# Two conditioned transformer layers: the first norm of a tile turned one step sooner, and the mask of one group added by VectorE

## What was changed

For tiles 2 to 31 (numbered through both layers) the turning of the normed tokens moves from step `u` for tile `u + 1` to the end of step `u` for tile `u + 2`: TensorE turns them ahead of `values`, into banks A0 and A1, and the low parts of y are written at the end of the step. The first product of queries and keys takes the place in TensorE's order where the turning stood. The load of `x_in` goes to the head of the step in the DMA queue, and the statistics and the norm move ahead within the step. In layer 1, for group 3, the product that adds the mask row is left out; VectorE adds the row from SBUF as it moves the scores to `exps`, and takes the maximum and subtracts there.

```diff
+        MASKED = (3,)
+        NMASK = 2 * len(MASKED)
...
+        def y_soon(u):
+            return known(u) and u < 1
+        def y_bank(tile, pair):
+            return (A[0], B[1] if known(tile) and tile < 2 else A[1])[pair]
...
 # GpSimd, step
+                if n is not None and b is not None:
+                    first_rstd(u + 2)
                 if a == 1:
                     rotated(u + 1, 0)
...
 # ScalarE, step
-                if a is not None:
+                if y_soon(u):
                     first_high(u + 1, 0)
                 if b is not None:
                     second_norm(u, 0)
-                if a is not None:
+                if y_soon(u):
                     first_high(u + 1, 1)
...
                     exponential(u, 3, 1)
+                if n is not None and b is not None and a == 1:
+                    first_norm(u + 2)
+                    first_columns(u + 2, n)
...
-                if n is not None:
+                if n is not None and b is None:
                     first_norm(u + 2)
                     first_columns(u + 2, n)
+                elif n is not None:
+                    first_high(u + 2, 0)
+                    first_high(u + 2, 1)
...
 # TensorE: scores
-                await_(pe, s_sub, upto(u, 2 * G, 2 * g + b - 1))
+                if g > 0:
+                    pe.wait_ge(*scores_taken(u, layer, g - 1, b))
+                else:
+                    await_(pe, *scores_taken(u - 1, 0 if known(u) and u == NT else layer, G - 1, b))
+                if g == 0 and a is not None and not y_soon(u):
+                    pe.wait_ge(y_lo, upto(u + 1, 2, b + 1))
...
-                    if layer == 1:
+                    if layer == 1 and g not in MASKED:
                         row = mrow[:, s].rearrange("p (o s) -> p o s", o=1).to_broadcast([P, NJ, S])
                         ins = nc.tensor.matmul(dst, mean_w[:, :], row, start=False, stop=True)
 # TensorE, step
                     project(u, 0)
-                if a is not None:
+                if a is not None and y_soon(u):
                     first_turn(u + 1, 0, b)
                     first_turn(u + 1, 1, b)
+                elif a is not None:
+                    queries_keys(u + 1, a, 0, b)
...
                     turn_probs(u, 3, 1, a)
+                if n is not None and b is not None:
+                    first_turn(u + 2, 0, n)
+                    first_turn(u + 2, 1, n)
                 if a is not None:
                     values(u + 1, a, 0, b)
...
 # VectorE
+            def mask(u, g, b):
+                s = slice((2 * g + b) * S, (2 * g + b + 1) * S)
                 dve.wait_ge(pe_s, upto(u, 2 * G, 2 * g + b + 1))
+                await_(dve, pe_pt, upto(u, 2 * G, 2 * g + b - 1))
+                if b == 0:
+                    dve.wait_ge(mrow_in, upto(u - NT, 16, 16))
+                nc.vector.tensor_tensor(by_head(exps[:, b, :]), by_head(A[b][:, :]),
+                                        mrow[:, s].bitcast(F32).rearrange("p (o s) -> p o s", o=1).to_broadcast([P, 8, S]),
+                                        ALU.add).then_inc(s_masked, 1)
+            def maximum(u, layer, g, b):
+                if layer == 1 and g in MASKED:
+                    mask(u, g, b)
+                    dve.wait_ge(s_masked, upto(u - NT, NMASK, masked_units(g, b)))
+                    src = exps[:, b, :]
+                else:
+                    dve.wait_ge(pe_s, upto(u, 2 * G, 2 * g + b + 1))
+                    src = A[b][:, :]
+                nc.vector.tensor_reduce(mx[:, b, :], by_head(src), AX.X, ALU.max).then_inc(s_max, 1)
...
 # VectorE, step
-                if a is not None:
+                if y_soon(u):
                     y_scale(u + 1, 0)
...
+                if n is not None and b is not None:
+                    first_statistics(u + 2)
...
                     second_aggregate(u, 2)
-                if n is not None:
+                if n is not None and b is None:
                     first_statistics(u + 2)
                     first_aggregate(u + 2)
+                elif n is not None:
+                    for pair in range(2):
+                        y_scale(u + 2, pair)
+                        y_shift(u + 2, pair)
...
                     second_aggregate(u, 3)
+                if n is not None and b is not None:
+                    y_low(u + 2, 0)
+                    y_low(u + 2, 1)
```

More of the change, by code:

```diff
@@ L199, in build @@
         pe_v, v_moved, v_ones = sem("pe_v"), sem("v_moved"), sem("v_ones")
-        pe_s, s_max, s_sub, s_exp = sem("pe_s"), sem("s_max"), sem("s_sub"), sem("s_exp")
+        pe_s, s_masked, s_max, s_sub, s_exp = sem("pe_s"), sem("s_masked"), sem("s_max"), sem("s_sub"), sem("s_exp")
         pe_pt, pt_moved = sem("pe_pt"), sem("pt_moved")
@@ L271, in qk_bank @@
             return (A + B)[i]
-        def y_bank(pair):
-            return (A[0], B[1])[pair]
+        def y_soon(u):
+            return known(u) and u < 1
+        def y_bank(tile, pair):
+            return (A[0], B[1] if known(tile) and tile < 2 else A[1])[pair]
         def pair_of(buf, pair):
@@ L289, in head_rows, with masked_units, scores_taken @@
             return E[:, 0:2 * P].rearrange("p (b x q) -> p b x q", b=2, x=NX)[:, :, x, :]
+        def masked_units(g, b):
+            return 2 * sum(m < g for m in MASKED) + (b + 1 if g in MASKED else 0)
+        def scores_taken(tile, layer, g, b):
+            if layer == 1 and g in MASKED:
+                return s_masked, upto(tile - NT, NMASK, masked_units(g, b))
+            return s_sub, upto(tile, 2 * G, 2 * g + b + 1)
         def chunk_taken(tile, layer, i):
@@ L474, in gated_bias, with next_x @@
                       .then_inc(gbias2_in, 16)
+            def next_x(u, n):
+                wait_apart(sp, sp_passed, (pe_yt, upto(u + 1, 2, 2)))
+                if n == 1:
+                    wait_apart(sp, sp_passed, (x_stored, upto(u + 2 - NT, 16, 16)))
+                sp.dma_start(x_in, tokens_of(u + 2, n)).then_inc(x_loaded, 16)
             def step(u, n, a, b, c, p):
+                if n is not None and not y_soon(u):
+                    next_x(u, n)
                 if b == 0 and not (known(u) and u == 0):
@@ L506, in step @@
                     sp.dma_start(x1m, x1b).then_inc(x1_moved, 16)
-                if n is not None:
[L508 to L511, removed]
+                if n is not None and y_soon(u):
+                    next_x(u, n)
                 if b == 0 and not (known(u) and u == 0):
@@ L529, in step @@
                         ff_load(3, 1)
-                    wait_apart(sp, sp_passed, (pe_s, upto(u + 1, 2 * G, 0)))
+                    wait_apart(sp, sp_passed, (pe_s, upto(u + 1, 2 * G, 0)), (s_masked, upto(u + 1 - NT, NMASK, 0)))
                     sp.dma_start(mrow[:, :].bitcast(F32), mask_tiles[u + 1 - NT].partition_broadcast(P))\
@@ L777, in first_high @@
                 await_(act, pe_v, upto(tile, 2, 0))
-                nc.scalar.copy(pair_of(yb[0], pair), y_bank(pair)[:, :].rearrange("p (c n) -> p c n", c=KC)).then_inc(y_hi, 1)
+                nc.scalar.copy(pair_of(yb[0], pair), y_bank(tile, pair)[:, :].rearrange("p (c n) -> p c n", c=KC)).then_inc(y_hi, 1)
             def second_high(tile, pair):
@@ L911, in step @@
                     high_piece(2, 0, 2)
+                if known(u) and u == NT - 2:
+                    act.wait_ge(mod_done, 32)
+                if n is not None and b is not None and a == 0:
+                    first_norm(u + 2)
+                    first_columns(u + 2, n)
                 if a == 1:
@@ L971, in step @@
                     high_piece(2, 1, 2)
-                if known(u) and u == NT - 2:
-                    act.wait_ge(mod_done, 32)
-                if n is not None:
+                if n is not None and b is None:
                     first_norm(u + 2)
                     first_columns(u + 2, n)
+                elif n is not None:
+                    first_high(u + 2, 0)
+                    first_high(u + 2, 1)
                 if known(u) and u == 0:
@@ L1044, in first_turn @@
                 pe.wait_ge(xn_ready, upto(tile, G, 2 * pair + 2))
-                if attn is not None:
-                    pe.wait_ge(*((s_sub, upto(tile - 1, 2 * G, 5)), (pv_norm, upto(tile - 1, 2 * G, 4)))[pair])
+                if attn is not None and known(tile) and tile < 2:
+                    pe.wait_ge(*(scores_taken(tile - 1, attn, 2, 0), (pv_norm, upto(tile - 1, 2 * G, 4)))[pair])
+                elif attn is not None:
+                    pe.wait_ge(s_sub, upto(tile - 2, 2 * G, 7 + pair))
                 for c in range(KC):
                     for g in range(2):
-                        ins = nc.tensor.transpose(y_bank(pair)[:, (2 * c + g) * P:(2 * c + g + 1) * P],
+                        ins = nc.tensor.transpose(y_bank(tile, pair)[:, (2 * c + g) * P:(2 * c + g + 1) * P],
```

(75 more changed lines are left out.)

## The computation

```python
# layer 0
y = _layernorm(x, ln1_g, ln1_b) * (1.0 + gamma1[:, None, :]) + beta1[:, None, :]
x = x + _attention(y, qkv_w, qkv_b, proj_w, proj_b) * alpha1[:, None, :]
z = _layernorm(x, ln2_g, ln2_b) * (1.0 + gamma2[:, None, :]) + beta2[:, None, :]
x = x + (gelu(z @ fc1_w + fc1_b) @ fc2_w + fc2_b) * alpha2[:, None, :]
# layer 1
h = _ada_norm(x, cond, ln1_g, ln1_b, ada1_w, ada1_b)
q, k, v = _split_heads(h @ wq + bq), _split_heads(h @ wk + bk), _split_heads(h @ wv + bv)
q, k = _apply_rotary(q, sin, cos), _apply_rotary(k, sin, cos)
scores = einsum('bhqd,bhkd->bhqk', q, k) / np.sqrt(HD)
scores = jnp.where(attn_mask[:, None, None, :], scores, -jnp.inf)
attn = jax.nn.softmax(scores, axis=-1)
...
```

## Baseline

| what | value |
|---|---|
| time, median of 3 runs | 1839.49 us (1836.41 to 1839.64) |
| profiled execution: its own time / span | 1836.52 us / 1834.7 us |
| busy in the span: TensorE, weight load, VectorE, ScalarE, GpSimd | 1782.2, 1632.8, 1245.4, 1229.0, 850.6 us |
| TensorE busy, 250 to 850 us (layer 0) | 593.64 of 600 us |
| TensorE busy, 1100 to 1700 us (layer 1) | 596.38 of 600 us |
| VectorE busy, the same two stretches | 417.10 and 407.25 of 600 us |
| granted TensorE clock, the same two stretches | 1.00 and 1.00 |

### One profiled run, no edit

One profiled execution on the slowest core, in us unless ns is written; L12 is line 12 of the kernel. 1 busy time (PEld: TensorE's weight loads), 2 busy tenths in 40 slices (PEclk: granted clock), 3 DMA queues, 4 the chain that ended last, 5 costly groups with the idle time before them and its releaser, 6 DMA issues.

```text
span 1834.7 us, 41549 instructions
## 1 busy us (share of the span) xinstructions
PE 1782.2 (97%) x12623; PEld 1632.8 (89%) x12623; DVE 1245.4 (68%) x2985; ACT 1229.0 (67%) x2265; POOL 850.6 (46%) x1036
## 2 busy tenths in 40 slices
PE   7799999999999999999999999999999999999998
PEld 6688999888989888999899999999999999999986
DVE  6777776677676667676687666676766776766751
ACT  4466766766766766777667767667767666767663
POOL 2233434333433433433645556555566555566544
PEclk9899999999999999999999999999999999999999
DMA  6545435445535444554353333333333333332321
GB/s 168 145 111 127 126 90 127 103 114 126 126 97 121 109 109 126 129 134 114 111 161 99 110 85 98 108 97 103 92 102 91 105 101 105 89 110 86 97 72 35
DMA packets 331147, 199.94 MB, mean 109 GB/s; under 512 B 161090, under 2 KB 315716, under 8 KB 331076
## 3 DMA queue, kind: packets, MB, share of 16 engines
q1 hardware_dynamic: 331076, 199.06, 41.0%
HBM read 80.98 MB, written 17.33 MB: 54 GB/s over the span
## 4 chain that ended last, share of the span: by engine, by line
PE 67%; DVE 12%; issue 8%; POOL 5%; SPq 3%; ACT 2%; DMA 2%; POOLq 0%; DVEq 0%; ACTq 0%
PE D L1186 15%; PE C L995 15%; PE B L1142 7%; PE B L995 7%; PE A L1109 6%; PE A L995 5%; PE B L1128 4%; PE E L995 3%; DVE mx L1462 3%; POOL q_flat L657 2%; POOL h_lo L611 2%; PE A L1114 2%; DVE o_sb L1486 1%; DVE exps L1468 1%; DMA rotation<-rotation 1%
## 5 line engine op out<-in xcount | busy, mean ns | idle before, releaser
L611 POOL TENSOR_TENSOR h_lo<-hact,h_hi 128x512 fp32r<-128x512 f32 x256 | 330.7, 1292 | 234.9 <-ACT h_hi L818 221.7
L1186 PE MATMUL D<-wgt_hi,h_hi 128*128 128x256 f32 x1024 | 263.6, 290 | 0.0
L827 ACT COPY probs_turned<-B 128x512 f32<-128x512 f32 x256 | 149.1, 583 | 169.0 <-PE B L1128 169.0
L1109 PE MATMUL A<-k_pad,q_pad 128*128 128x256 f32 x1536 | 256.3, 294 | 5.3 <-DMA q_pad<-q_flat 2.4
L1186 PE MATMUL D<-wgt_lo,h_hi 128*128 128x256 f32 x1024 | 255.7, 282 | 0.0
L1142 PE MATMUL B<-v_blocks,probs_turned 128*128 128x68 f32 x2048 | 254.0, 271 | 1.2 <-ACT probs_turned L827 1.2
L1142 PEld LDWEIGHTS B<-v_blocks,probs_turned 128*128 128x128 f32 x2048 | 248.3, 192 | 6.3 <-ACT probs_turned L827 2.3
L813 ACT ACTIVATE hact<-C,b_col 128x512 f32<-128x512 f32 x256 | 175.7, 686 | 82.7 <-PE C L995 80.4
L1462 DVE TENSOR_REDUCE mx<-A 128x8 f32<-128x512 f32 x256 | 174.3, 681 | 70.5 <-PE A L1114 42.9
L1109 PEld LDWEIGHTS A<-k_pad,q_pad 128*128 128x128 f32 x1536 | 211.2, 191 | 9.5 <-issue 3.2
L822 ACT ACTIVATE exps<-exps 128x512 f32<-128x512 f32 x256 | 161.5, 632 | 86.2 <-DVE exps L1468 83.9
(11 more groups left out here) (141 smaller groups left out, 3869.0 us busy)
## 6 DMA issues: line engine op xcount, KB each, us to landing
k_pad<-k_flat SPq DMA_DIRECT2D x512, 64.0 KB, 2.1
q_pad<-q_flat SPq DMA_DIRECT2D x256, 128.0 KB, 2.3
gates<-gates SPq DMA_DIRECT2D x64, 256.0 KB, 4.4
x_bias<-x_bias SPq DMA_DIRECT2D x32, 512.0 KB, 3.3
rotation<-rotation SPq DMA_DIRECT2D x256, 64.0 KB, 1.9
x_in<-in_x SPq DMA_DIRECT2D x16, 512.0 KB, 4.6
gates<-gated_bias SPq DMA_DIRECT2D x32, 256.0 KB, 4.8
x_res<-in_x SPq DMA_DIRECT2D x16, 512.0 KB, 4.8
```

What stands on the lines that cost most here:

```text
L611: pool.tensor_tensor(hb[1][:, m % 2, :], hact[:, m % 2, :], hb[0][:, m % 2, :].bitcast(F32), ALU.subtract).then_inc(h_lo, 1)
L1109: ins = nc.tensor.matmul(dst, qpad[g % 2][:, c, p, b, :, :].rearrange("p x s -> p (x s)"), kpad[g % 2][:, c, q, :, b * S:(b + 1) * S], sta ...
L1186: ins = nc.tensor.matmul(Dk[g // 2][:, (g % 2) * D:(g % 2 + 1) * D], hb[p][:, m % 2, g * P:(g + 1) * P], w_slice(q, W_FF2, D, m, 0, D), st ...
```

## Expected

TensorE was taken to bound the kernel (busy 596.38 of 600 us in the second layer). New wait 18 us, less 7.7 us of products and 6 us from y, given as about 4.5 us longer: 1844 us, between 1832 and 1853.

## On the chip

Run time went up by 0.78%.

The change made the kernel slower: 1853.93 us median of 6 runs (1849.99 to 1855.3) against 1839.84 us before (1836.41 to 1840.81), a ratio of 1.0078 with a 95% interval of [1.0067, 1.009]. The profiled execution has a span of 1852.9 us against 1834.7. The profiled run of before (1836.52 us) lies 3.3 us under its median and that of after (1854.66 us) 0.7 us above, so the two profiles stand 4 us further apart than the medians.

What follows compares the result with a forecast made beforehand.

Steps and rivals of the forecast that it cites:

- The direction: Whole kernel: about 4.5 us longer; chances slower 0.47, within 0.2% 0.29, faster 0.24.
- the largest term: Group 3, second layer: VectorE's additions make TensorE's output projection wait about 1.18 us a tile, some 18 us in all.
- The sum 18 - 7.7 - 6: Whole kernel: new wait 18 us, less products saved 7.7 us and y's gain 6 us, given as about 4.5 us longer.
- two additions a tile on VectorE, each priced like the subtraction: Group 3, second layer: each addition priced by the 0.72 us from maximum's start to subtraction's; 1.44 us put in a tile.
- a slack of 0.74 us: Second layer: from the low part of the heads' end, 1399.35, to the output projection's weight load at 1400.09.
- The rival forecast: Additions hide in gaps up VectorE's queue, new wait near 0.4 us a tile, kernel 1832 us; faster given 0.24.
- The products saved: Group 3, second layer: four mask products a tile at 0.12 us go, 0.48 us a tile, 7.7 us over 16 tiles.
- What y gives: TensorE's waits for the gelu (2.3 us in eleven tiles) and first-layer residual (3.0 us) mostly go; 6 us.
- I count 6 us for both layers: Both layers: total gain from moving y's turning, through TensorE's waits for gelu and residual.
- wide enough: End of the step: y's new place looked wide enough on ScalarE and VectorE; no cost was counted for it.

Runs made afterwards that it cites:

- mask alone: The kernel before, with only the mask row of group 3 moved to VectorE, in SBUF, y left in place: 1852.51 us, ratio 1.0077 to before.
- y alone: The kernel after, with the mask row of group 3 added by TensorE again: 1829.65 us, ratio 0.9954 to before.

## Review

### Why the prediction was wrong

The direction was right, and the largest term was put in the right place: the additions lengthen VectorE's queue behind the scores of group 3 (the last 128 tokens of a tile), and TensorE waits for its end. Its size was wrong, and two terms were missing: the longer subtraction and the start. (The sum 18 - 7.7 - 6 is 4.3 us and not 4.5; nothing hangs on it.)

**The main cause: VectorE's part in the mask.** With the earlier turning of y (the normed tokens, scaled and shifted) kept and the mask given back to TensorE, the kernel took 1829.65 us, where the kernel before took 1837.94 us beside it; with the mask on VectorE it took 1853.93 us. The mask thus cost 24.3 us by these medians (22.8 us by the ratios), 1.61 us a tile in layer 1 (56.53 against 54.92). The prediction had 1.18 us of new wait less 0.48 us of saved products, 0.70 us a tile net, about 10.3 us in all.

**The step that failed most: "two additions a tile on VectorE, each priced like the subtraction", and nothing else.** The price of an addition was right: from an addition's start to the next instruction's it is 0.73 and 0.71 us. But the subtraction changed as well: it had one large operand in PSUM and now has both in SBUF. It takes 0.69 us when GpSimd is still, and 1.48 and 0.93 us in most tiles, where it meets an operation of GpSimd and ends 0.55 us after it. With the masked scores kept in PSUM and the rest of the change as it was, the subtraction took 0.69 us, a tile 55.53 us and the kernel 1838.17 us. Where the scores lie is thus 1.00 us of the 1.61 us a tile, as much as the two subtractions had grown (1.02 us). The Trainium skill says in "GPSIMD Engine Reference", section "Specifications", that GpSimd's SBUF interfaces are shared with VectorE and that there is contention with VectorE instructions that have two SBUF inputs. The trace agrees: the addition and the maximum, with one SBUF input, kept their 0.69 us beside GpSimd, and the subtraction with two did not.

**A wait that was overlooked.** TensorE waits for that late queue in two places, not one. The cosine product, VectorE's part of the rotary turn of the queries, empties bank B0; it stands in the same queue between the two halves of the scores, and TensorE's turning of the probabilities needs that bank. Between the last matmuls ahead of it and the turning lie 1409.09 - 1407.59 = 1.50 us, where 0.48 us lay before; at the projection it is 1.40 us where it was 0.47 us. Together TensorE lost 1.95 us a tile there. The queue grew by 2.42 us and there was a slack of 0.74 us less 0.44 us saved in the scores, so about 2.1 us had to come out somewhere. By this count the second place adds no cost of its own: it takes a part of the same delay sooner. The rival forecast, in which the additions hide further up the queue, did not come about: the two waits are listed with 0.86 and 0.78 us in one tile, where it had 0.4 us.

**The products saved** were sized rightly: from the start of one half of the scores of group 3 to the next product it is 0.80 us (1405.83 to 1406.63) where it was 1.02 us, so 0.44 us a tile against the 0.48 us forecast.

**What y gives** was undersized, and its total came near by luck. "I count 6 us for both layers" came from waits of 0.2 to 0.3 us a tile, and with the earlier turning alone the kernel did become 8.3 us faster; but the tiles gained more than that, and the start gave 8.0 us of it back. A tile of layer 0 took 54.32 us against 54.81, a tile of layer 1 54.92 against 55.57, and in ten tiles of layer 1 TensorE was busy without a gap. That is about 0.5 to 0.65 us a tile, two to three times what the listed waits had. A likely reason, which no run isolates: the recorded end of a matmul lies behind the start of the next when they follow closely, so a listed wait leaves out that overlap. At the two waits above the list has 0.86 and 0.78 us where the starts show 1.02 and 0.93 us.

**The start was left out.** The prediction held the new place of y for "wide enough" and put the start at nothing; all its rows come from the middle of the kernel. In the first steps the place is not wide enough: the store of the first tile came 9.6 us later. Beginning the earlier turning one tile later brought that store to 162.89 us, against 163.32 us before. In the median this was worth 4.8 us (2.2 us by the ratios), with runs that spread over 8 us, so the size of this part is less sure than its place. VectorE's queue was late there, after a wait of 2.20 us for the load of a coming tile; how much of the loss that makes was not taken apart.

**The terms do not add up.** The prediction added the price of the mask and the gain of y. With the mask moved and y left in its old place the kernel took 1852.51 us, 14.6 us more than before, where about 10.3 us were forecast; with y moved too, the mask cost 24.3 us. In the layer with the mask, the gain of y was lost as long as the mask stayed on VectorE: a tile took 56.42 us with the mask alone and 56.53 us with both. The subtraction in SBUF took 996 ns on average with the mask alone and 1196 ns with both, as that of the first half began 0.4 us sooner within a GpSimd operation. Where the layers change, between the 11th and the 18th store, the profile after is 2.18 us longer than before: y alone took 4.48 us off this stretch, and the mask put 6.66 us on.

### What to carry to other kernels

When work moves to an engine with slack, price every instruction whose operands move with it, not only the one that is added: here two SBUF inputs on VectorE cost nothing more while GpSimd was still, and 0.24 to 0.80 us more an instruction where it worked. Slack is a property of one place in the queue: follow the queue from the added work to each place where the bounding engine waits for it, banks to be emptied included, and add up what is put in before you compare. Two moves that meet in the same queue need a run each and a run together, as their prices may not add. And read the first steps of a pipelined kernel by themselves; a new order that fits the steady state can miss its load in the start.

### What the runs showed of the hardware

- A VectorE subtraction of 128x512 float32 with both tensors in SBUF took 0.69 us with GpSimd still and 0.93 to 1.65 us where it met a GpSimd tensor operation: all 29 of these in the execution after ended 0.54 to 0.56 us after the end of one.
- The delay goes the other way too. With the mask alone moved, a GpSimd operation of this size that began at 1009.55 us, 0.07 us after such a subtraction, took 1.78 us where most took 1.29 us, and the subtraction kept its 0.69 us.
- In the start of the kernel after, TensorE's mean granted clock from 90 to 100 us was 0.59, between its two levels of 1.2 and 2.4 GHz, where it was 1.00 before. TensorE's wait of 3.6 us had ended at 85.52 us and that of 2.4 us at 92.46 us, and six products of the scores took 1.62 us there against 0.96 us at 98.37 us, when the clock was up again. The kernel before had its low stretch sooner: 0.66 from 80 to 90 us, after a wait of 2.9 us.
